# Causal attention with the values held in TensorE, row sums from ScalarE's exponentials, and inverses spread by products

**Profile.** The page is one execution under the profiler, slowest core; times in us unless marked ns, Lnnn a source line. Parts: engine busy times, 40 slices in busy tenths (PEclk is TensorE's granted clock), DMA queues, the critical chain, the costliest instruction groups (busy, mean ns, idle before and its releaser), DMA issues.

```text
span 477.8 us, 9716 instructions
## 1 busy us (share of the span) xinstructions
PE 383.8 (80%) x3828; PEld 272.8 (57%) x3828; DVE 268.8 (56%) x853; ACT 149.0 (31%) x316; POOL 100.4 (21%) x107
## 2 busy tenths in 40 slices
PE   8996978968587577989999999999899438888300
PEld 4875855746355453764577776777683225577300
DVE  1465668344557749956565576676645464276421
ACT  1423565453222113112345445444310000244100
POOL 2402032001313314213000000010002766000674
PEclk9757899797799955557999999999757755999755
DMA  8651000000690000004900000000000000232211
GB/s 307 277 220 75 1 3 4 5 18 4 161 254 1 1 1 0 16 18 163 400 0 5 5 5 1 22 6 5 0 6 21 25 16 25 78 96 92 63 44 36
DMA packets 27365, 29.66 MB, mean 62 GB/s; under 512 B 20056, under 2 KB 25176, under 8 KB 26680
## 3 DMA queue, kind: packets, MB, share of 16 engines
q1 hardware_dynamic: 23776, 25.73, 16.4%
q0 software_dynamic: 1536, 1.58, 1.2%
q10 hardware_dynamic: 2016, 1.84, 1.2%
HBM read 21.53 MB, written 7.86 MB: 62 GB/s over the span
## 4 chain that ended last, share of the span: by engine, by line
PE 63%; DVE 15%; issue 8%; POOL 6%; ACT 4%; DMA 1%; DVEq 1%; POOLq 0%; SPq 0%; ACTq 0%
PE bank L1338 52%; PE bank L1341 11%; POOL windows L533 4%; DVE q_sum L827 2%; POOL rstd L465 2%; DVE windows L1309 1%; DVE ln_parts L902 1%; DVE xT L919 1%; DVE ln_mv L908 1%; DVEq L1306 1%; ACT xT L623 1%; ACT xT L767 1%; ACT head_buf L602 1%; DMA windows<-y_slots,addr 0%; DVE sc_sb L857 0%
## 5 line engine op out<-in xcount | busy, mean ns | idle before, releaser
L1338 PE MATMUL bank<-windows 65*64 65x64 f32 (+3 forms) x976 | 98.9, 269 | 3.8 <-DVE windows L1309 1.9
L465 POOL TENSOR_TENSOR rstd<-ln_v,mhalf 128x6 f32<-128x6 f32 x18 | 27.5, 1526 | 234.8 <-DVE ln_v L910 234.8
L1338 PEld LDWEIGHTS bank<-windows 65*64 65x64 f32 (+3 forms) x976 | 69.1, 156 | 6.1 <-ACT windows L763 3.1
L1228 DVE TENSOR_REDUCE xT<-bank 96x2 f32<-96x384 f32 (+1 forms) x48 | 26.5, 552 | 43.6 <-PE bank L1338 43.6
L734 ACT ACTIVATE head_buf<-head_buf 96x384 f32<-96x384 f32 x48 | 25.1, 523 | 69.9 <-DVE head_buf L1231 69.9
L1338 PE MATMUL bank<-zero 128*64 128x512 f32 x60 | 34.8, 738 | 2.2 <-DVE hL L1294 1.1
L1338 PE MATMUL bank<-xT 64*64 64x64 f32 (+2 forms) x192 | 34.1, 326 | 2.2 <-ACT xT L549 0.9
L1338 PEld LDWEIGHTS bank<-xT 64*64 64x64 f32 (+2 forms) x192 | 24.4, 184 | 16.7 <-issue 5.5
L1341 PE MATMUL bank<-w_tok,xT 128*128 128x128 f32 (+2 forms) x98 | 18.9, 329 | 18.4 <-DVE xT L919 11.0
L533 POOL DMA_INDIRECT windows<-y_slots,addr x24 | 22.7, 947 | 46.2 <-DMA y_slots<-windows 39.2
L1341 PE MATMUL bank<-w_tok,windows 128*128 128x128 f32 (+1 forms) x184 | 30.5, 312 | 0.9 <-DMA windows<-x_slots 0.4
(11 more groups left out here) (227 smaller groups left out, 604.7 us busy)
## 6 DMA issues: line engine op xcount, KB each, us to landing
big<-in_x SPq DMA_DIRECT2D x4, 2048.0 KB, 11.7
big<-in_w_experts SPq DMA_DIRECT2D x1, 6144.0 KB, 18.7
x_slots<-zero SPq DMA_DIRECT2D x1, 1792.0 KB, 8.6
y_slots<-zero SPq DMA_DIRECT2D x1, 1792.0 KB, 15.4
windows<-x_slots SPq DMA_DIRECT2D x14, 128.0 KB, 2.1
y_slots<-windows ACTq DMA_DIRECT2D x14, 128.0 KB, 1.8
hL<-tokens_in SPq DMA_DIRECT2D x4, 192.0 KB, 2.4
w_ssm<-in_w_ssm SPq DMA_DIRECT2D x1, 448.0 KB, 8.6
```

Of the source, the lines that this page charges most:

```text
L465: pool.tensor_tensor(stat(rstd, k), stat(ln_v, k), mhalf[:, 0:L], ALU.pow).then_inc(hf["ln_rstd"][k], 1)
L1228: link(red(S_max[:, n % 3, 0:heads], scores, AX.X, ALU.max))
L1338: return nc.tensor.matmul(out, lhsT, rhs, start=start, stop=stop, **kw)
```

**Starting point.**

| what | value |
| --- | --- |
| three runs | 478.06, 482.26, 482.76 us, median 482.26 |
| the profiled execution | 479.65 us |
| its span, first to last instruction | 477.8 us |
| mean granted clock of TensorE | 0.807 |
| busy over the span: PE, DVE, ACT, POOL | 80%, 56%, 31%, 21% |

**Computes.**

```python
q = (x @ Wq).reshape(B, T, H, D).transpose(0, 2, 1, 3)
k = (x @ Wk).reshape(B, T, H, D).transpose(0, 2, 1, 3)
v = (x @ Wv).reshape(B, T, H, D).transpose(0, 2, 1, 3)
wei = jnp.einsum('bhtd,bhsd->bhts', q, k) * scale
wei = wei + bias[None]
wei = jnp.where(causal[None, None], wei, -jnp.inf)
wei = jax.nn.softmax(wei, axis=-1)
out = jnp.einsum('bhts,bhsd->bhtd', wei, v)
out = out.transpose(0, 2, 1, 3).reshape(B, T, H * D)
return out @ Wo + bo
```

**Change tried.** The weighting is turned round. The values of a head (96 keys, 32 columns, no column of ones any more) are the stationary operand, and 96 columns of transposed probabilities are streamed. Head j of four writes to output partitions 32j to 32j + 31, so the output comes out already transposed, and the four transposes and ScalarE's copy of it go. A long unit holds only two heads, so two long units are weighted together (after the second), with three buffers PT instead of two. The row sums come from elsewhere: in long units ScalarE computes the exponential straight from the scores in PSUM, one instruction for each head, with the negated maximum as bias and the sum as second output, and VectorE no longer subtracts; in short units VectorE subtracts as before and sums S itself in the next step. Once a part VectorE inverts the 16 columns of sums, TensorE spreads them over the 32 partitions of each head (16 products of a broadcast column with the identity, into bank 2), ScalarE copies that, and VectorE multiplies the weighted values by it. The output product moves from slot 4 to slot 3. Scores of long units now wait for the exponential, not the subtraction, of the unit three before. GpSimd no longer sets the column of ones.

```diff
-        V = over(4, [HALF, 2, 2, AH, AD + 1])
+        V = over(4, [HALF, 2, 2, AH, AD])
...
-        PT = over(4, [HALF, 2, UNIT])
-        o_inv = over(1, [HALF, 2, AH])
-        o_n = over(2, [HALF, 2, AH, AD])
+        PT = over(4, [HALF, 3, UNIT])
+        p_sum = over(1, [HALF, 2, 2, 4])
+        p_inv = over(2, [HALF, 2, 2, 4])
+        o_inv = over(2, [128, 4 * HALF])
...
                     act.wait_ge(s["S_centered"], n + 1)
-                    nc.scalar.activation(S[:, n % 3, :], S[:, n % 3, :], ACT.Exp).then_inc(s["S_exped"], 1)
+                    if a == 0:
+                        nc.scalar.activation(S[:, n % 3, :], S[:, n % 3, :], ACT.Exp).then_inc(s["S_exped"], 1)
+                    else:
+                        if n >= 3:
+                            act.wait_ge(s["PT_ps"], n - 2)
+                        for k in range(heads):
+                            ins = nc.scalar.activation(S[:, n % 3, keys * k:keys * k + keys],
+                                                       bank[5 + n % 3][0:HALF, keys * k:keys * k + keys], ACT.Exp,
+                                                       bias=S_max[:, n % 3, k:k + 1], accum_out=p_sum[:, 1, h0 // 4, h0 % 4 + k:h0 % 4 + k + 1])
+                        ins.then_inc(s["S_exped"], 1)
...
-                if b and slot == 3:
-                    act.wait_ge(s["oT_ps"], b)
-                    copy(oT[:, :, :].rearrange("p a t -> p (a t)"), bank[0][:, 0:4 * HALF]).then_inc(s["oT_ready"], 1)
...
+                if b and slot == 1:
+                    act.wait_ge(s["spread_ps"], b)
+                    copy(o_inv[:, :], bank[2][:, 0:4 * HALF]).then_inc(s["spread_ready"], 1)
...
                     dve.wait_ge(s["PV_ps"], 6 * b)
-                    if b >= 2:
-                        dve.wait_ge(s["oT_ps"], b - 1)
-                    for a in range(2):
-                        o = bank[1 + a][0:HALF, 0:AH * (AD + 1)].rearrange("p (h d) -> p h d", h=AH)
-                        link(nc.vector.reciprocal(o_inv[:, a, :], o[:, :, AD]))
-                        ins = tt(o_n[:, a, :, :], o[:, :, 0:AD], o_inv[:, a, :].unsqueeze(2).broadcast_to([HALF, AH, AD]), ALU.mult)
-                    ins.then_inc(s["o_ready"], 1)
+                    dve.wait_ge(s["spread_ready"], b)
+                    tt(oT[:, :, :], bank[1][:, 0:4 * HALF].rearrange("p (a t) -> p a t", t=HALF),
+                       o_inv[:, :].rearrange("p (a t) -> p a t", t=HALF), ALU.mult).then_inc(s["o_ready"], 1)
...
+                    if n % 3:
+                        if n >= 3:
+                            dve.wait_ge(s["S_exped"], n - 2)
+                        red(S_max[:, n % 3, 0:heads], scores, AX.X, ALU.max, negate=True).then_inc(s["S_centered"], 1)
+                    else:
...
+                if b and slot == 0:
+                    dve.wait_ge(s["S_exped"], 6 * b)
+                    nc.vector.reciprocal(p_inv[:, :, :, :], p_sum[:, :, :, :]).then_inc(s["P_inv"], 1)
+                if n < UNITS and n % 3 == 1:
+                    dve.wait_ge(s["S_exped"], n)
+                    if b:
+                        dve.wait_ge(s["P_inv"], b)
+                    link(red(p_sum[:, 0, slot // 3, :], S[:, 0, :].rearrange("p (h k) -> p h k", h=4), AX.X, ALU.add))
...
+            def weigh(m):
+                group, a = m % 6 // 3, int(m % 3 > 0)
+                at = HALF * (2 * a + group)
+                for c in range(a + 1):
+                    for j in range(4):
+                        if a == 0:
+                            probs = PT[:, m % 3, HALF * j:HALF * j + HALF]
+                        else:
+                            block = 2 * (j % 2) + c
+                            probs = PT[:, (m - 1 + j // 2) % 3, HALF * block:HALF * block + HALF]
+                        ins = mm(bank[1][32 * j:32 * j + 32, at:at + HALF], V[:, m // 6 % 2, c, 4 * group + j, :], probs,
+                                 start=c == 0, stop=c == a, skip_group_check=True)
+                return ins
+            def spread_sums():
+                for a in range(2):
+                    for group in range(2):
+                        at = HALF * (2 * a + group)
+                        for j in range(4):
+                            ins = mm(bank[2][32 * j:32 * j + 32, at:at + HALF], p_inv[:, a, group, j:j + 1].broadcast_to([HALF, AD]),
+                                     ident[0:HALF, 0:HALF])
+                ins.then_inc(s["spread_ps"], 1)
...
-                        pe.wait_ge(s["S_centered"], n - 2)
+                        pe.wait_ge(s["S_exped" if a else "S_centered"], n - 2)
...
-                    for k in range(4):
-                        ins = transpose(bank[0][:, HALF * k:HALF * k + HALF],
-                                        o_n[:, k // 2, 4 * (k % 2):4 * (k % 2) + 4, :].rearrange("p h d -> p (h d)"), HALF)
-                    ins.then_inc(s["oT_ps"], 1)
-                if b and slot == 4:
-                    pe.wait_ge(s["oT_ready"], b)
...
-                if 2 <= n < UNITS + 2:
+                if 2 <= n < UNITS + 2 and (n - 2) % 3 != 1:
...
+                    if m % 6 == 5:
+                        pe.wait_ge(s["P_inv"], m // 6 + 1)
+                        spread_sums()
+                    weigh(m).then_inc(s["PV_ps"], 1 if m % 3 == 0 else 2)
```

More of the change, by code:

```diff
@@ L726, in _ @@
             query(0)
-            act.wait_ge(s["ones_set"], 2)
+            act.wait_ge(s["ones_set"], 1)
             key(0)
@@ L993, in value @@
                 dve.wait_ge(s["QKV_ps"], 3 * b + 3)
-                copy(V[:, b % 2, :, :, 0:AD], bank[0][0:HALF, :].rearrange("p (a h d) -> p a h d", a=2, h=AH))\
+                copy(V[:, b % 2, :, :, :], bank[0][0:HALF, :].rearrange("p (a h d) -> p a h d", a=2, h=AH))\
                     .then_inc(s["V_ready"], 1)
@@ L1204, in _ @@
             norm_c(1, half(hL, 1))
-            dve.wait_ge(s["ones_set"], 2)
+            dve.wait_ge(s["ones_set"], 1)
             key(0)
@@ L1836, in _ @@
                         pe.wait_ge(s["o_ready"], m // 6)
-                    parts = keys // HALF
-                    for k in range(heads):
-                        for c in range(parts):
-                            at = HALF * (parts * k + c)
-                            ins = mm(bank[1 + a][0:HALF, (AD + 1) * (h0 + k):(AD + 1) * (h0 + k + 1)],
-                                     PT[:, m % 2, at:at + HALF], V[:, (m // 6) % 2, c, h0 + k, :],
-                                     start=c == 0, stop=c == parts - 1)
-                    ins.then_inc(s["PV_ps"], 1)
+                    if m % 6 == 5:
+                        pe.wait_ge(s["P_inv"], m // 6 + 1)
+                        spread_sums()
+                    weigh(m).then_inc(s["PV_ps"], 1 if m % 3 == 0 else 2)
                 if n == ROUTE_TURN:
```

32 lines of the change are left out of this document (14 added, 18 removed).

**Estimate beforehand.** TensorE's streaming was taken to bound the attention loop. Eight parts of -1.32 us (-10.6), with -1.25, -1.2 and -0.7 at the loop's end, gave -13.7 from 479.65: 466 us, range 455 to 477.

**Outcome.** Change in run time: -3.0%.

| | before | after |
| --- | --- | --- |
| median (lowest to highest), four runs each | 482.51 us (478.06 to 482.87) | 468.77 us (464.2 to 473.45) |
| ratio | 1 | 0.9695, 95% interval 0.9609 to 0.9782 |
| the profiled execution, its span, mean granted clock | 479.65, 477.8 us, 0.807 | 464.2, 462.4 us, 0.823 |
| forecast | | 466 (455 to 477), faster |

A forecast was written before the change was run, and what follows sets the result against it.

The forecast's parts named there:

- New waits of TensorE: Per attention part: 0.3 us before the second q/k product and 0.04 before the fifth unit's transposes, counted as 0.35.
- the wait for ScalarE's copy: Between the old output transposes and the output product; its removal counted as 0.19 us a part, ends 0 and 0.5.
- The slower rival: Weighting and spreading records not side by side: 501 us one at a time, no gain from 0.037 us a record; chance 0.05.
- rival 473: ScalarE takes over in the attention loop if the sum output costs 0.5 us instead of 0.08: 473 us; chance 0.10.
- no small ScalarE row is above 0.16: Argument against ScalarE taking over in the attention loop: small ScalarE instructions in the trace take at most 0.16 us.
- VectorE's wait for the copy of the spread inverses: At slot 2 of a part, behind ScalarE's two key copies: counted as nothing, 0.5 to 0.9 us without cover.
- The end of the loop: Last part and just behind it: -1.25 us at half clock, -1.2 for transposes and their copy, -0.7 for a shorter pause.
- The pause before unit 44: Sign near the loop's end: TensorE's pause of 1.62 us, on VectorE's old normalisation, should fall under 1 us.
- clock rival: The clock stays up in the last part because the pause shrinks: -10 us, time 456; chance 0.15.
- half-clock differences double: Last part at the lower clock: the difference of 3.43 us removed and 2.18 added counts a second time, -1.25.
- It lies 2.6 under the median of the three runs: Starting point: profiled 479.65 us against median 482.26; the same gain from that median would read 468.5, but 466 was kept.
- given back behind the loop: Rival: the gain is lost behind the attention loop, where a transfer or the clock decides; within 1%, chance 0.04.

The follow-up runs named there:

- serial_spread: Changed kernel with the 16 spreading products written head by head, eight records in a row to the same 32 output partitions: 479.45 us in one execution.
- merge_blocks: Changed kernel with the short unit weighted together with the two long ones behind it, two blocks a part instead of four: ratio 0.9453 to the kernel before.
- gathers_late: Changed kernel with GpSimd's first 12 gathers waiting for the last group's store instead of a middle one's: ratio 0.9838 to the kernel before.
- vector_sums: Changed kernel without the sum output of the long units' exponentials, VectorE summing all units: ratio 0.9739 to the kernel before.

**Why the prediction was right, and where it was not.**

**The part.** Forecast -1.32 us, measured -1.50. Added blocks and spread: 2 x 0.396 for the short blocks, 0.561 for the long block that stands alone, and 1.220 for the spread with the long block right behind it, 2.57, as forecast. New waits of TensorE: 0.16 before the transposes of the short unit in slot 3, behind its exponential, a place that the prediction's list does not have, and 0.11 before the second q/k product, where it had 0.3; together 0.27 (forecast 0.35). So what was removed is 1.50 + 2.57 + 0.27 = 4.34, forecast 4.24. The difference of 0.10 is for the most part the wait for ScalarE's copy, which the prediction took at 0.19. The last scores record and the first record of the output product of before:

```profile
297.48 0.48 PE L1338 MATMUL bank<-windows 128*96 128x384 f32 x1
298.00 0.30 PE L1338 MATMUL bank<-w_exp,head_buf 128*96 128x64 f32 x1
```

They stand 0.52 apart, where the changed kernel has 0.32, and the second record of the product begins 0.13 behind its first instead of 0.055: 0.28 in all. Smaller terms about cancel: the weightings cost 0.02 more each than taken, a wait of 0.075 before the values' product went too, and four blocks put 0.04 each on the scores behind them.

**Column groups.** The price of a pass (0.0825) and of a block (0.23), drawn from another stage with 128 rows, held to 0.01 us with 96 rows; `serial_spread` and `merge_blocks` show both by edits. The prediction did not have the 0.04 that a block adds at the scores behind it. The slower rival (groups not side by side, 501 us) had its place right: written in the wrong order, the spread alone takes back 1.06 of the 1.50 us. Its sum leaves out the 0.92 of going in and out that stands in its own zero point; with it, it would have read some 509. The Trainium skill (TensorEngine Tiling, Key Properties) says that a change of tiling mode drains TensorE and that tiles work independently. The trace fits both: each change costs 0.093 us, and four heads start 0.007 us apart. The Trainium skill (TensorE: Matmul & The Clock Gate, Measured speedup vs the span model) gives 2.38 for three column tiles. Four do better here: eight passes of four take 0.683 us, 0.085 each, where one 96-column product takes 0.083.

**ScalarE and VectorE.** The sum output costs 0.08 a head, as taken; ScalarE does not take over (rival 473). The prediction's "no small ScalarE row is above 0.16" misread the trace, where one activation of 128x12 takes 0.21; no term hung on it. VectorE's wait for the copy of the spread inverses, which I counted at nothing, is there and longer than my 0.5 to 0.9, 1.3 us a part, and TensorE does not feel it:

```profile
L1225 DVE TENSOR_TENSOR head_buf<-bank,xT 128x384 f32<-128x384 f32 x1 | 0.6, 558 | 1.3 <-ACT xT L755 1.3
```

**The end of the loop.** The pause before unit 44 is 0.54 us (forecast under 1), but a second one, behind VectorE's routing work, takes its place four steps later, as the prediction's "against" for the clock rival had it:

```profile
323.62 1.31 PE L1357 MATMUL bank<-windows 96*32 96x96 f32 x11 [0.54 <-DVE head_buf L1225]
...
331.65 0.53 PE L1360 MATMUL bank<-w_tok,head_buf 96*96 96x96 f32 x4 [1.74 <-ACT head_buf L739]
...
332.70:336.50 3.80, 3.80 (x62) 3.39 (x60) 1.99 (x7) 0.48 (x2) 0.00 (x0) 0.50 0.00 0
```

The granted clock falls to its lower level at 332.7, right behind that pause, and covers 3.8 us of the loop where the earlier trace rows had 18. The second execution of before shows that this is not the change's doing alone: there the same first pause (1.63) was followed by one of 1.13 that ended at 341.90, and the clock fell at 342.6, behind the second, and covered 6.8 us. So the term "half-clock differences double" (-1.25) came from an execution whose clock was low for longer than usual.

**The sum.** Forecast -13.7; -13.7 between the medians, -13.5 between the two executions of like clock (475.9 and 462.4), of which the loop has 14.0. That the sum fits so closely is in part luck: eight parts of -1.50 are -12.0 where the forecast had -10.6, so the end of the loop gave some 2.0 (an estimate, the rest of the 14.0) where the forecast had 3.15 (1.25, 1.2 and 0.7). That 466 also lies near the profiled 464.2 is partly chance: the execution that I worked from lacked the stall (7.8 us less than usual behind the loop) and had a slow clock ahead of and in the loop. The step to blame is "It lies 2.6 under the median of the three runs", which took one execution for the median shifted as a whole; it was one with two large deviations of opposite sign. And the rival "given back behind the loop" looked fulfilled in the first pair of profiles; only a second profile of the kernel before showed that nothing was given back.

**What to carry over.**

Values held and probabilities streamed paid here, where four heads fill the column groups: price such a block as passes plus one overhead (here 0.083 and 0.23 us, and 0.04 at the scores behind it), write consecutive products to different groups, and put blocks together until the transposes lose their cover. A stall in the profile after that the profile before lacks isn't yet the change's: profile the kernel before a second time, which costs one run, before building theories on it. In a loop that TensorE bounds, work moved to ScalarE is worth what it frees on VectorE in the stretches where VectorE is late, not in the others.

**What the runs showed of the hardware.**

- Gathers that GpSimd issues every 1.25 us hold up TensorE when they run beside its last groups, as far as one execution without them shows: in the changed kernel TensorE ends 103.6 us behind the last output product, 91.5 where the gathers wait (`gathers_late`). In 12 of the 13 profiled executions in which gathers began there, the stall was seen. How they do it, and why the first execution of before was spared, stays open.
- Records to one column group follow each other 0.082 us apart, and records to other groups pass them: in `serial_spread` head j + 1 begins beside the fifth record of head j.
- Going to products with 64 rows of weights costs 0.09 us as well: from the last scores record to the first of a q, k or values product 0.414 us pass where 0.322 pass to transposes, and as much is lost on the way back, three times a part (some 0.55 us) in the changed kernel, and in the kernel before where nothing else is waited for. An edit against it was not tried.
- The sum output of an exponential is an instruction record of its own, 0.19 us long, and lengthens ScalarE's busy time by 0.08 a head (`vector_sums`).
